# Bulk loads moved from SyncE's and GpSimd's queues to ScalarE's, and a new order of work in the front of a fused attention and expert kernel

**Trace summary.** One profiled execution on the slowest core, in us unless ns is written; L12 is line 12 of the kernel. 1 busy time (PEld: TensorE's weight loads), 2 busy tenths in 40 slices (PEclk: granted clock), 3 DMA queues, 4 the chain that ended last, 5 costly groups with the idle time before them and its releaser, 6 DMA issues.

```text
span 116.1 us, 2498 instructions; the slowest of 8 cores (114.0 to 116.1 us)
## 1 busy us (share of the span) xinstructions
PE 103.8 (89%) x825; PEld 95.5 (82%) x825; DVE 75.1 (65%) x288; ACT 58.4 (50%) x147; POOL 48.1 (41%) x87
## 2 busy tenths in 40 slices
PE   6859995199998999999999999999999999999850
PEld 6749594189596999799999969999899999999740
DVE  5655996014998697577368977368987657524562
ACT  4073347033353888854975623636644846636220
POOL 7538970008057305749401959500767802330000
PEclk9985599755599999999999999999999999999996
DMA  2999999940000000000000000000010000100011
GB/s 75 167 303 225 261 228 234 358 175 3 0 9 0 0 6 3 0 0 8 0 0 0 8 0 0 0 0 0 6 45 0 0 6 6 45 0 0 6 45 45
DMA packets 2887, 6.58 MB, mean 57 GB/s; under 512 B 432, under 2 KB 1710, under 8 KB 2618
## 3 DMA queue, kind: packets, MB, share of 16 engines
q1 hardware_dynamic: 2682, 5.77, 18.2%
q0 software_dynamic: 192, 0.65, 2.2%
HBM read 5.86 MB, written 0.52 MB: 55 GB/s over the span
## 4 chain that ended last, share of the span: by engine, by line
PE 65%; DVE 13%; DMA 9%; issue 4%; POOL 3%; ACT 1%; SPq 1%; DVEq 0%; POOLq 0%
PE pb L1330 23%; DMA er<-least 7%; PE pb L1320 7%; PE pb L1321 6%; PE pb L1322 6%; PE pa L1193 4%; PE pa L1235 2%; DMA xs<-in_x 2%; PE pa L1179 2%; POOL rstd L422 2%; PE pa L1167 2%; PE pa L1352 2%; PE pa L1300 2%; PE pb L1167 1%; PE pa L1350 1%
## 5 line engine op out<-in xcount | busy, mean ns | idle before, releaser
L635 ACT ACTIVATE hT<-pb,prm 128x256 f32<-128x256 f32 x64 | 26.8, 469 | 16.1 <-PE pb L1322 15.9
L1330 PE MATMUL pb<-w2s,hT 128*128 128x128 f32 x256 | 33.8, 275 | 0.0
L1330 PEld LDWEIGHTS pb<-w2s,hT 128*128 128x128 f32 x256 | 31.1, 192 | 0.2 <-ACT hT L635 0.2
L986 DVE SCALAR_TENSOR_TENSOR acc<-pb,wr,acc 128x128 f32<-128x128 f32 x56 | 17.2, 343 | 15.7 <-PE pb L1330 15.6
L1320 PE MATMUL pb<-xnh,w1l 128*128 128x256 f32 x64 | 20.7, 324 | 0.0
L1322 PE MATMUL pb<-xnh,w1h 128*128 128x256 f32 x64 | 18.1, 282 | 0.0
L1321 PE MATMUL pb<-xnl,w1h 128*128 128x256 f32 x64 | 18.0, 282 | 0.0
L1320 PEld LDWEIGHTS pb<-xnh,w1l 128*128 128x128 f32 x64 | 12.2, 190 | 1.1 <-issue 0.8
L1321 PEld LDWEIGHTS pb<-xnl,w1h 128*128 128x128 f32 x64 | 12.1, 190 | 0.0
L1322 PEld LDWEIGHTS pb<-xnh,w1h 128*128 128x128 f32 x64 | 12.1, 188 | 0.0
L477 POOL TENSOR_TENSOR w1l<-w1f,w1h 128x512 fp32r<-128x512 f32 x4 | 5.4, 1379 | 14.0 <-ACT w1h L595 14.0
(11 more groups left out here) (187 smaller groups left out, 211.0 us busy)
## 6 DMA issues: line engine op xcount, KB each, us to landing
w1f<-in_w SPq DMA_DIRECT2D x1, 1024.0 KB, 15.2
w2s<-in_w SPq DMA_DIRECT2D x1, 1024.0 KB, 11.2
vbd<-in_ctx_v SPq DMA_DIRECT2D x1, 792.0 KB, 9.2
out<-res SPq DMA_DIRECT2D x4, 128.0 KB, 1.8
er<-in_er_in POOLq DMA_DIRECT2D x1, 420.0 KB, 15.7
xs<-in_x SPq DMA_DIRECT2D x1, 384.0 KB, 5.0
gmat<-in_gens SPq DMA_DIRECT2D x1, 384.0 KB, 6.2
cT<-in_ctx_t SPq DMA_DIRECT2D x1, 384.0 KB, 7.3
```

Of the source, the lines that this page charges most:

```text
L635: a.activation(hT[:, e % 2, f, :], pb[:, f, 0:T], ACT.Gelu, bias=b1[:, HF * e + f:HF * e + f + 1]).then_inc(s_h, 1)
L986: ins = v.scalar_tensor_tensor(out=acc[:, par, c, :], in0=product, scalar=weight, in1=acc[:, par, c, :], op0=ALU.mult, op1=ALU.add)
L1330: ins = m.matmul(pb[:, 2 + e % 2, D * c:D * c + D], hT[:, e % 2, f, P * c:P * c + P], w2s[:, HF * e + f, :], start=(f == 0), stop=(f == HF ...
```

**Starting point.**

| what | us |
|---|---|
| device time, median of 3 (117.92 to 118.3) | 118.02 |
| the profiled execution's own time | 118.0 |
| its span, slowest of the 8 cores (114.0 to 116.1) | 116.1 |
| TensorE busy in the span | 103.8 (89%) |
| VectorE, ScalarE, GpSimd busy | 75.1, 58.4, 48.1 |
| chain that ended last: TensorE, VectorE, transfers | 65%, 13%, 9% |
| of it, the one transfer `er<-least` | 7% |

**Computes.**

```python
q = layernorm(x)                                   # k = v = ctx
ig, fg = [q,k,v] @ ig_kernel + ig_bias, [q,k,v] @ fg_kernel + fg_bias
cums   = cumsum(log_sigmoid(fg))                   # over the 64 tokens
log_D  = tril(cums[t] - cums[s]) + ig[s]
m      = max(log_D, axis=-1)
D      = exp(log_D - m)
C      = (q @ k.T / sqrt(DH)) * D                  # per head
h      = C / (max(abs(C.sum()), exp(-m)) + eps) @ v
x      = x + head_norm(h) * outnorm_weight
...
xn  = layernorm(layernorm(x)) * gamma + beta
h   = gelu(xn @ ew1[e] + eb1[e])                   # all 8 experts
moe = sum_e w[e] * (h @ ew2[e] + eb2[e])           # top 2 weights, others 0
for i in range(3): moe = moe @ expm(gens[i])
abel = gelu(xn @ abel_w + abel_b); gate = sigmoid([abel, moe] @ gc_w + gc_b)
out = x + layernorm(x) + abel * (1 - gate) + moe * gate
```

**Change tried.** On SyncE's queue the fixed rows of the first batch go ahead of the generators, and `w1`, `params`, the second `vbd` and `w2` are gone. ScalarE issues `w1` and `params` behind its first log sigmoid, and the second batch's `el`, `er` (until now GpSimd's), `vbd` and `w2` behind its first copies for the exponentials. The other lists get a new order: on VectorE four series terms move from ahead of `decayed(0)` to behind it; on ScalarE `query_heads(1)` moves behind `head_rstd(0)`, and `least_normalizer(0)` and `decay(0)` ahead of `exp_transposed(1)`; on TensorE `gates_t(0)` and `scores(0)` come ahead of the exponentials' first powers, and two steps of the exponentials come later.

```diff
@@ SyncE
-            load_tiles(xs, x4, 1, s_x)
+            load_tiles(xs, x_tiles, 1, s_x)
+            sp.dma_start(el[0][:, :, :], el_in[:, 0:NB[0]]).then_inc(s_fixed[0], 16)
+            sp.dma_start(er[0][:, :, :, :], er_in[:, :, 0:NB[0]]).then_inc(s_fixed[0], 16)
             sp.dma_start(gmat[:, :, :, :], gens).then_inc(s_gens, 16)
             load_tiles(cT, ctx_t, 1, s_c)
-            sp.dma_start(el[0][:, :, :], el_in[:, 0:NB[0]]).then_inc(s_fixed[0], 16)
-            sp.dma_start(er[0][:, :, :, :], er_in[:, :, 0:NB[0]]).then_inc(s_fixed[0], 16)
             load_tiles(vbd, ctx_v, 0, s_v)
-            sp.dma_start(w1f[:, :, :], w1).then_inc(s_w1, 16)
-            sp.dma_start(prm[:, :], params).then_inc(s_params, 16)
             decay_rows(0)
-            load_tiles(vbd, ctx_v, 1, s_v)
-            sp.dma_start(w2s[:, :, :], w2).then_inc(s_w2, 16)
             decay_rows(1)
@@ GpSimd
             scan_rows()
-            g.dma_start(el[1][:, :, :], el_in[:, NB[0]:N]).then_inc(s_fixed[1], 16)
-            g.dma_start(er[1][:, :, :, :], er_in[:, :, NB[0]:N]).then_inc(s_fixed[1], 16)
             query_rstd(1)
@@ ScalarE
+            def expert_loads():
+                act.dma_start(w1f[:, :, :], w1).then_inc(s_w1, 16)
+                act.dma_start(prm[:, :], params).then_inc(s_params, 16)
+
+            def later_loads():
+                t0, t1 = BATCHES[1]
+                act.dma_start(el[1][:, :, :], el_in[:, NB[0]:N]).then_inc(s_fixed[1], 16)
+                act.dma_start(er[1][:, :, :, :], er_in[:, :, NB[0]:N]).then_inc(s_fixed[1], 16)
+                act.dma_start(vbd[:, t0:t1], ctx_v[:, t0:t1]).then_inc(s_v[1], 16)
+                act.dma_start(w2s[:, :, :], w2).then_inc(s_w2, 16)
...
             log_sigmoid(0)
+            expert_loads()
             exp_power(0)
             exp_transposed(0)
+            later_loads()
             transposed(1)
             exp_power(1)
-            exp_transposed(1)
-            least_normalizer(0)
             transposed(2)
             transposed(3)
-            query_heads(1)
+            least_normalizer(0)
             decay(0)
+            exp_transposed(1)
             weights_high(0)
             weights_high(1)
             log_sigmoid(1)
+            weights_high(2)
             head_squares(0)
+            weights_high(3)
             head_rstd(0)
-            weights_high(2)
-            weights_high(3)
+            query_heads(1)
             least_normalizer(1)
@@ VectorE
-                dve.wait_ge(s_poly_v, GROUP - 1 + 2 * (GROUPS - 1))
+                dve.wait_ge(s_poly_v, GROUP - 1 + 2 * (GROUPS - 1 - i))
...
                 yield from heads(0)
-                yield from pause(3)
+                series_term(0, 2)
+                yield from pause(2)
                 head_variance(0)
...
             gate_bias(0)
+            together(chain(running(0), decay_rows(0)))
             query_norm(1)
-            together(chain(running(0), decay_rows(0)))
             query_norm(2)
             query_norm(3)
             for k in range(1, GROUP):
                 series_term(2, k)
-            for i in (1, 0):
-                for k in range(2, GROUP):
-                    series_term(i, k)
             decayed(0)
             gate_bias(1)
+            for k in range(2, GROUP):
+                series_term(1, k)
             together(first_tile(), second_batch())
             norm_stats(0)
+            series_term(0, 3)
+            norm_apply(0)
             exp_join(0)
             half_gate_bias()
-            norm_apply(0)
+            norm_low(0)
             series_transposed()
             decayed(1)
-            norm_low(0)
@@ TensorE
             gates(0)
-            exp_powers(0)
             gates_t(0)
-            exp_powers(1)
-            exp_powers(2)
             scores(0)
+            each(exp_powers)
+            each(exp_powers_3)
             transposes(1)
-            each(exp_powers_3)
-            gates(1)
-            least_normalizer(0)
             transposes(2)
             transposes(3)
+            least_normalizer(0)
+            gates(1)
             gates(2)
             exponents(0)
             gates(3)
             values(0)
             gates_t(1)
             each(exp_join, 1)
+            warm_up(FILL, 2)
             scores(1)
-            warm_up(FILL, 2)
-            each(exp_join, 0)
             least_normalizer(1)
             warm_up(FILL, 2)
             exponents(1)
             norm_t(0)
-            each(exp_turn)
+            each(exp_join, 0)
             exponents(2)
             exponents(3)
+            each(exp_turn)
             logits(0)
```

More of the change, by code:

```diff
@@ L366, in normalizer_cols @@
             return bank[:, 0:NH * NB[i]]
+        x_tiles = x.rearrange("p (t c) d -> p t c d", c=C)
         block = stack.enter_context(nc.Block())
@@ L390, in store @@
                 sp.dma_start(out[:, C * t:C * t + C], res[:, t]).then_inc(s_out, 16)
-            x4 = x.rearrange("p (t c) d -> p t c d", c=C)
-            load_tiles(xs, x4, 0, s_x)
+            load_tiles(xs, x_tiles, 0, s_x)
             sp.dma_start(fst[:, :], first).then_inc(s_first, 16)
             load_tiles(cT, ctx_t, 0, s_c)
-            load_tiles(xs, x4, 1, s_x)
+            load_tiles(xs, x_tiles, 1, s_x)
+            sp.dma_start(el[0][:, :, :], el_in[:, 0:NB[0]]).then_inc(s_fixed[0], 16)
+            sp.dma_start(er[0][:, :, :, :], er_in[:, :, 0:NB[0]]).then_inc(s_fixed[0], 16)
             sp.dma_start(gmat[:, :, :, :], gens).then_inc(s_gens, 16)
             load_tiles(cT, ctx_t, 1, s_c)
-            sp.dma_start(el[0][:, :, :], el_in[:, 0:NB[0]]).then_inc(s_fixed[0], 16)
-            sp.dma_start(er[0][:, :, :, :], er_in[:, :, 0:NB[0]]).then_inc(s_fixed[0], 16)
             load_tiles(vbd, ctx_v, 0, s_v)
-            sp.dma_start(w1f[:, :, :], w1).then_inc(s_w1, 16)
-            sp.dma_start(prm[:, :], params).then_inc(s_params, 16)
             decay_rows(0)
-            load_tiles(vbd, ctx_v, 1, s_v)
-            sp.dma_start(w2s[:, :, :], w2).then_inc(s_w2, 16)
             decay_rows(1)
```

**Effect.** The edit cost 4.2% of the run time.

The changed kernel takes 123.6 us in the median of four executions (122.36 to 125.43) beside 118.16 us for the kernel before on the same chip: ratio 1.0425, 95% interval 1.0337 to 1.0513. It is slower by about 5 us. Executions in which some cores were held at a lower clock (here the longest) are left out of every ratio and of every other time; where that leaves one or two times of a kernel, those are named instead of a median, and a profile of such an execution, marked * in the table of stages, serves for the stages alone.

A forecast was written before the change was run, and what follows sets the result against it. The front was taken to hang on the late transfer of `least`, the last 75 us on TensorE. Gains of 3.5 and 1.5 us less 1.2 made 3.8 us, so 114.2 us, range 112.4 to 116.2.

The forecast's parts named there:

- The steady part is not touched.: The last 75 us, bound by TensorE at nearly full clock: the change can only make them begin earlier.
- The rows wait behind `w1f` on their queue, and on an empty one they land about 4 us sooner.: Front: the copies of `least`, landing 8.38 us after issue behind `w1f`, gain about 4 us and land near 18 us.
- The 3.5 us read from the second batch: Second batch's `least` pair on an empty queue: issued from 32.24, product starts at 35.78, 3.5 us from issue to use.
- The first exponents gain 3.5 us.: Front, TensorE: first exponents start at about 19.3 instead of 22.86 us, as ScalarE's six issues delay the second tile's gates.
- A shorter wait gives back 1.5 us of clock.: TensorE from 23 to 32 us, at clock 0.51 after the idle wait: less waiting returns about 1.5 us.
- Against it about 1.2 us of moved work.: Two series terms before the heads, one in the heads' chain, `exp_turn` before the first expert: about 1.2 us lost together.
- The way to the other side: Rows still take 8 us as later bulk fills the engines; moved terms and issues are loss: about 119.2 us; slower 0.09.

**Why the prediction was wrong.**

The main cause of the outcome is the new order of work, not the loads: with the order alone the kernel took 125.5 us, with the order's three late moves undone and the loads kept 117.9 us, beside 118.0 and 118.1 for the kernel before. The three moves are `query_heads(1)` on ScalarE behind `head_rstd(0)`, four series terms on VectorE behind `decayed(0)`, and the exponentials' last two steps (`exp_join(0)`, `exp_turn`) late in TensorE's list. Each makes TensorE's list wait on its way to the logits (`logits(0)`, its first product of the steady part). The largest of the two that were measured by themselves is the first: ScalarE copies the second tile's queries only behind the first tile's head norm, and their scores (`scores(1)`) stand in TensorE's list ahead of everything that the first expert needs. With that one move alone, TensorE idled 4.3 us ahead of the scores on the slowest core, and the way from the first exponents (`exponents(0)`) to the logits took 21.9 us instead of 16.8.

The clock takes its share of this: behind the idle time the scores took 1.98 us instead of 1.08, and on the three cores of that kernel where twelve filler products behind them took 2.93 us the way was 23.4 us, on the two where they took 1.60 it was 21.7 and 21.8.

- **The steady part is not touched.** Right: 76.4 us before and after, from the logits to the end.
- **The rows wait behind `w1f` on their queue, and on an empty one they land about 4 us sooner.** The mechanism was wrong. With the loads alone changed, the queue was empty and the rows still took 8.65 us, because the bulk now on ScalarE's queue filled the same engines; with four of the six bulk loads issued after the first decay instead, they took 3.90. The Trainium skill says so in DMA: Bandwidth & Descriptors, section "Issuing engines are not separate DMA queues": transfers started by different engines run on the same 16 engines and interleave. This case's trace agrees, with 8.65 us on an empty queue. The 3.5 us read from the second batch could not tell the two apart, as there the queue and the engines were both empty (a DMA share of 0.01 from 32 to 41 us). In the full change the rows stood no longer on the chain: they were issued before or among the four later loads, and TensorE came to the exponents after its gates' products without a wait.
- **The first exponents gain 3.5 us.** The size was off: 1.6 in the median of the cores (21.91 to 20.35), 2.9 on the core from which the prediction was read. That was still a gain.
- **A shorter wait gives back 1.5 us of clock.** TensorE's half clock did not go away, it moved. On the slowest core of each kernel it stood at 0.51 from 23 to 32 us and at 1.00 from 32 to 41 before; after, at 0.62 in both. The first exponents there fell from 2.07 to 0.98 us, but the filler products and second exponents behind the new idle time took 2.93 and 1.60 us instead of 1.60 and 1.03.
- **Against it about 1.2 us of moved work.** This is the step that failed: from the first exponents to the logits the changed kernel lost 6.4 us (16.84 to 23.24). The prediction priced the series terms and `exp_turn` as work of their own, and passed over `query_heads(1)`, which adds no work. What counted was not how long the moved work takes but which entry of another engine's list waits for it. That holds for `exp_turn` too: the logits wait for `decayed(1)` on VectorE, which stands there behind the copy of `exp_turn`'s product, and TensorE idled 1.34 us for it. ScalarE's norm waited too: `norm_rstd(0)`, ready at 35.6 us, ran at 37.3, because `least_normalizer(1)` ahead of it waited for TensorE behind the scores; here that cost nothing, as TensorE came to the transposes that use it only at 41.1. With 1.6 us gained and 6.4 lost, the sum is a loss of 4.8 where the kernel lost about 5.
- **The series terms were mis-sized as well.** Alone a term takes 0.56 us; in their new place two of them took up to 1.63 us each.

The instructions that write the series' tile on core 6 of the changed kernel (shortest, median and longest in ns, first and last start):

```profile
L816 DVE SCALAR_TENSOR_TENSOR poly<-tm,poly x6: 540/558/1630, 16.9 to 34.4; 128x384 f32<-128x384 f32 x6
```

The two slow ones in VectorE's timeline there (start us, length us):

```profile
23.65 3.18 DVE L816 SCALAR_TENSOR_TENSOR poly<-tm,poly 128x384 f32<-128x384 f32 x2
```

And GpSimd's timeline:

```profile
23.59 2.82 POOL L474 TENSOR_TENSOR w1l<-w1f,w1h 128x512 fp32r<-128x512 f32 x2 [7.89 <-ACT w1h L590]
```

They ran beside GpSimd's subtractions for the experts' weights: 23.59 to 26.41 us there, 23.65 to 26.83 here. With the terms put back ahead of the first decay all six took 0.55 to 0.56 us on four cores; on the others one of them took 0.68 to 1.18, as one did on every core of the kernel before (1.17 to 1.18). With the terms as the only move the logits came 18.2 us behind the first exponents, 1.5 later than with all three moves undone.

- **The way to the other side** was named as rows that still take 8 us, giving 119.2. It was real for the loads alone, which cost 2.6 us; but by the chain most of that, 1.9 us, is that the rows were ready later, behind the generators, which land later on SyncE's queue while a product of theirs stands first in TensorE's old list. In the full change it played no part, and the range had no room for the way that did come true.

Undoing one move at a time showed almost nothing (122.9, 122.9 and 123.1 us), though undoing all three gave back over 5 (117.9). From the first exponents to the logits, with the queries' copies back, the series terms and the exponentials' steps still cost 5.4 of the 6.4 us; with only the copies moved it was 5.1. Each of the two is enough to hold the list, so neither shows when the other stands. With the series terms alone it was 1.4 us, so together with them the exponentials' steps cost another 4. What these steps cost by themselves was not measured; in every kernel that had them in their new place the logits came (by the medians) 4.4 to 4.8 us behind the transposes for the experts, and 2.3 to 2.4 in every other.

**What to carry to other kernels.**

When a list of one engine is reordered, price each move by the entry of the other engines' lists that waits for it, and by everything behind that entry, not by the duration of what moves; an operation that seemed only to fill idle time may release another engine's list. When single undos show nothing, undo all moves together and then leave one in at a time. A small urgent transfer needs little bulk in flight at its moment, whatever queue the bulk is on: here issuing the bulk later helped (3.90 us instead of 8.65), moving it to another queue by itself did not.

**What the runs showed of the hardware.**

- A transfer of a few KB on an otherwise empty queue took 8.65 us while another queue's bulk kept the engines busy (a share of 1.05 from 22 to 25 us), and 3.90 us with 2.4 MB less of it in flight.
- A VectorE operation on two SBUF operands went from 0.56 to 1.63 us beside a GpSimd operation that reads SBUF. The Trainium skill, SBUF — State Buffer, section "SBUF: two separate sides", says that such a pair locks a shared port for the length of an instruction. The trace agrees as far as it goes, with these two lengths.
- After 3.8 to 5.4 us of idle time TensorE ran the same twelve filler products in 2.2 to 2.9 us on the eight cores of the changed kernel, instead of 1.60. With the queries' copies moved alone the granted clock from 32 to 41 us was 0.50 on the slowest core, the lower of its two levels (1.2 and 2.4 GHz), with 4.3 us of idle time ahead of it. Two other cores of that run, idle for 4.9 and 5.1 us, ran the scores slowly (1.98 and 1.89 us, against 1.08 with all three moves undone) but the fillers in 1.60 again: the longer idle time did not bring the longer stretch at the lower clock.
